# Leaving out four waits of TensorE that another wait of the same place implies

## The edit

At `scores` the wait for the q copy is dropped, because ScalarE copies q before k. Of the waits for the emptied attended values and for the subtracted scores, only one is made from unit 3 on: the first, since VectorE does the copy of unit u-3 behind the subtraction of unit u-1. At `attend` the wait for the zeroed buffers is dropped, since TensorE has made it at its start, and of the last two waits only the one for the subtracted scores is kept while there are units to score.

```diff
             def scores(g, n):
 
                 u, h, s = unit(g, n, T_LAG), half(n, T_LAG), slot(n, T_LAG, 2)
-                wait(pe, cq, u + 1)
                 wait(pe, ck, u + 1)
-                wait(pe, o_copied, u - 2)
-                wait(pe, subbed, u)
+                if u > 2:
+                    wait(pe, o_copied, u - 2)
+                else:
+                    wait(pe, subbed, u)
                 first = 0 if tslot(n, T_LAG) == 0 else 1
...
                 edge_in, windows_in = pairs * 32 + 32, pairs * 128 + 128
-                pe.wait_ge(zeroed, 1)
                 wait(pe, vw_edge[tile % 2], edge_in)
                 wait(pe, vw_ready[tile % 2], windows_in)
                 wait(pe, cp, u + 1)
-                wait(pe, o_copied, u)
-                wait(pe, subbed, at_most(unit(g, n, T_LAG), NUNITS))
+                if unit(g, n, T_LAG) <= NUNITS:
+                    wait(pe, subbed, unit(g, n, T_LAG))
+                else:
+                    wait(pe, o_copied, u)
                 for hp in range(4):
```

## The program it belongs to

```python
qkv = x @ Wqkv                       # 128 -> 3 x 1024, 16 heads of 64
q, k = l2norm(q) * qs, l2norm(k) * ksc
q = q * cos * scale + rotate_half(q) * sin * scale
k = k * cos * inv + rotate_half(k) * sin * inv
# windows of 32 queries, each against its own 32 keys and the 32 before
sim = jnp.einsum('bhwie,bhwje->bhwij', bq, bk2) * QK_SCALE
sim = jnp.where(mask, -jnp.finfo(sim.dtype).max, sim)
attn = jax.nn.softmax(sim, -1)
out = jnp.einsum('bhwij,bhwje->bhwie', attn, bv2)
x = out @ Wo + x
...
for i in range(DEPTH):               # 6
    x = attn_layer(shift_tokens(x), ...) + x
    x = ffn_layer(shift_tokens(x), ...) + x
```

## Where the time went without the edit

| what | value |
|---|---|
| time, median of 3 runs | 3523.07 us (3518.66 to 3529.74) |
| profiled execution: its own time, its span | 3525.28 us, 3523.5 us |
| TensorE matmul (PE) busy | 3241.9 us, 92% |
| TensorE weight load (PEld) busy | 2539.0 us, 72% |
| VectorE (DVE) busy | 2816.8 us, 80% |
| ScalarE (ACT) busy | 2640.4 us, 75% |
| GpSimd (POOL) busy | 2878.6 us, 82% |
| granted TensorE clock, mean | 0.983 of full speed |
| chain of work that ended last | PE 54%, DVE 19%, issue 14%, ACT 11%, POOL 2% |

### One profiled run, no edit

The page is one execution under the profiler, slowest core; times in us unless marked ns, Lnnn a source line. Parts: engine busy times, 40 slices in busy tenths (PEclk is TensorE's granted clock), DMA queues, the critical chain, the costliest instruction groups (busy, mean ns, idle before and its releaser), DMA issues.

```text
span 3523.5 us, 159255 instructions
## 1 busy us (share of the span) xinstructions
PE 3241.9 (92%) x64656; PEld 2539.0 (72%) x64656; DVE 2816.8 (80%) x6588; ACT 2640.4 (75%) x4953; POOL 2878.6 (82%) x2552
## 2 busy tenths in 40 slices
PE   3899999999998999999999999999999999999968
PEld 2677777777777777777777777777777777777735
DVE  7787888878788877888887788888788887887746
ACT  4687777777787778777877778787777777788635
POOL 4998888888888888898888889888888888898600
PEclk9999999999999999999999999999999999999989
DMA  3122322222232222232222222222232222222201
GB/s 88 51 63 67 82 74 60 71 65 63 79 80 52 78 66 63 73 83 58 75 65 64 70 78 70 55 72 63 66 81 75 62 69 64 64 74 63 70 18 39
DMA packets 170000, 235.44 MB, mean 67 GB/s; under 512 B 44486, under 2 KB 65476, under 8 KB 169284
## 3 DMA queue, kind: packets, MB, share of 16 engines
q1 hardware_dynamic: 169284, 225.30, 24.4%
HBM read 21.75 MB, written 2.10 MB: 7 GB/s over the span
## 4 chain that ended last, share of the span: by engine, by line
PE 54%; DVE 19%; issue 14%; ACT 11%; POOL 2%; ACTq 0%; DVEq 0%; DMA 0%; POOLq 0%
PE ps L464 12%; PE ps L471 11%; PE ps L586 8%; PE ps L510 7%; PE ps L549 4%; PE ps L489 4%; PE ps L522 4%; DVE t L923 3%; DVE smax L1108 3%; ACT qk L703 3%; DVE roots L949 2%; DVE dsub L1112 2%; DVE gate L1014 2%; ACT L729 2%; DVE bst L878 1%
## 5 line engine op out<-in xcount | busy, mean ns | idle before, releaser
L1196 POOL TENSOR_TENSOR qk<-qk,rot 128x512 f32<-128x512 f32 x768 | 989.5, 1288 | 135.1 <-DVE t L923 131.5
L1199 POOL TENSOR_TENSOR qk<-qk,t 128x512 f32<-128x512 f32 x768 | 985.6, 1283 | 69.3 <-DVE t L923 9.5
L923 DVE TENSOR_TENSOR t<-ps,rot 128x512 f32<-128x512 f32 x768 | 527.6, 687 | 392.7 <-ACT qk L703 382.3
L1209 POOL TENSOR_TENSOR qk<-qk,roots 128x512 f32<-128x512 f32 x768 | 791.8, 1052 | 6.6 <-DVE roots L995 6.6
L764 ACT ACTIVATE pT<-ps 128x512 f32<-128x512 f32 x384 | 229.9, 599 | 549.6 <-PE ps L471 549.6
L464 PE MATMUL ps<-wqkv_hi,xh 128*128 128x512 f32 x1152 | 567.7, 493 | 59.9 <-ACT qT L738 44.3
L932 DVE TENSOR_REDUCE roots<-sq 128x8 f32<-128x512 f32 x768 | 521.7, 679 | 0.0
L706 ACT ACTIVATE sq<-qk 128x512 f32<-128x512 f32 x768 | 485.1, 632 | 24.4
L703 ACT ACTIVATE qk<-ps 128x512 f32<-128x512 f32 x768 | 456.7, 595 | 61.6 <-PE ps L464 61.5
L471 PE MATMUL ps<-ident,qk 128*128 128x128 f32 x3072 | 462.7, 274 | 14.8 <-POOL qk L1209 11.9
L471 PEld LDWEIGHTS ps<-ident,qk 128*128 128x128 f32 x3072 | 380.1, 141 | 129.6 <-POOL qk L1209 16.6
(11 more groups left out here) (117 smaller groups left out, 6027.5 us busy)
## 6 DMA issues: line engine op xcount, KB each, us to landing
vw<-v_sb SPq DMA_DIRECT2D x1152, 128.0 KB
vw<-v_sb SPq DMA_DIRECT2D x768, 64.0 KB, 2.1
wqkv_raw<-L_ffn_Wqkv SPq DMA_DIRECT2D x36, 256.0 KB, 3.4
qk<-L_attn_X SPq DMA_DIRECT2D x16, 256.0 KB, 2.8
wo_sb<-L_ffn_Wo SPq DMA_DIRECT2D x6, 512.0 KB, 4.2
out<-t SPq DMA_DIRECT2D x8, 256.0 KB, 2.3
w_raw<-L_ffn_W SPq DMA_DIRECT2D x6, 341.0 KB, 3.1
w_sb<-L_ffn_W SPq DMA_DIRECT2D x12, 57.0 KB
```

The lines of the kernel that those rows point to most:

```text
L923: nc.vector.tensor_tensor(t2[:, s, kind, :].rearrange("p (h a d) -> p h a d", a=2, d=DH // 2), x, sin, ALU.mult).then_inc(rotated, 1)
L1196: nc.gpsimd.tensor_tensor(x, x, cos, ALU.mult).then_inc(cos_done, 1)
L1199: nc.gpsimd.tensor_tensor(y, y, t2[:, s, kind, :], ALU.add).then_inc(summed, 1)
L1209: nc.gpsimd.tensor_tensor(x, x, r, ALU.mult).then_inc(normed, 1)
```

## Timing with the edit

The kernel needs nearly the same time, 0.38% less.

The changed kernel took 3509.82 us (median of 9 runs, 3499.33 to 3513.07) against 3519.25 us for the kernel before (9 runs, 3516.13 to 3529.74). The ratio is 0.9962 with a 95% interval of 0.9949 to 0.9976: faster by 0.24 to 0.51%. The 3523.07 us from which the forecast was counted are the median of the first three of these runs of the kernel before. The two profiled executions differ by 12.3 us of span (3523.5 to 3511.2 us).

A forecast was written before the change was run, and what follows sets the result against it. TensorE, busy for 92% of the span, was taken to bound the kernel. From 3523.07 us, 4 us for attend's waits and 4 us of unexplained idle time, summed as about 7 us, gave 3516 us, within 3494 to 3531 us.

The forecast's parts named there:

- an undisturbed pair: Two waits dropped ahead of attend, undisturbed: worth 0.01 us or less, over 384 times 4 us; nothing at scores.
- attend's unexplained 11.8 us: Idle time of attend's matmuls that nothing visible explains; a third of it, 4 us, was to go.
- The rival on the fast side: Weight loads idle 160.8 us at attend, 82.4 at line 489; were waits the difference, 26 us back, 3497 us; faster: 0.30.
- More attends might meet an unfinished subtraction: TensorE arrives earlier against VectorE at attend; some 20 more meetings at 0.67 us each give 3536 us; slower: 0.10.
- The sum of about 7 us: Expected gain: 4 us for waits at attend, 4 us of unexplained idle time there, nothing at scores.
- the same: Outcome class for the whole kernel's time, neither faster nor slower, given a chance of 0.60.

## Looking back

### Why the direction was right and the reason was not

The main cause first. The change made the kernel faster by 0.38% (3519.25 to 3509.82 us) because it shortened TensorE's code, not because TensorE had fewer waits to work off. TensorE's code arrives in blocks of 16 KB, 256 instructions each. Once a layer six small loads bring the next layer's scales, and a block of code that is due in those 8 us comes late. In the kernel before, TensorE stood still at such a border four times, for 2.1 to 3.8 us, each time in the middle of attend. 765 instructions fewer moved the borders against the loads, and in the profiled execution three of the four stops went away and the fourth became shorter. This is shown from both sides: the changed kernel with 112 idle instructions (waits for a semaphore that was reached long before) at TensorE's start took 3522.07 us against 3521.73 us of the kernel before (ratio 0.9999, 0.9989 to 1.0009), and the kernel before with 104 such instructions and all its waits took 3513.2 us (0.9973, 0.9963 to 0.9983). With the six loads spread out and nothing else changed, the kernel before took 3511.93 us (0.9973, 0.9963 to 0.9982).

1. *The waits at their places are hidden, an undisturbed pair is worth 0.01 us or less, 4 us in all.* The reading was right, and even the 4 us did not show. From the start of the transposes of q and k to attend's start the median is 627 ns before and after, and the sum 292.7 and 293.1 us. With the loads of the scales spread, so that nothing stops in either kernel, the one with the four waits took 3511.93 us and the one without 3511.63 us. In the trace's records a semaphore instruction takes 51 ns and the next one mostly starts 105 to 126 ns behind it; ahead of the attend that starts at 2005.49 us the last one is recorded at 2004.58 us, while TensorE still has earlier matmuls to do.

2. *A third of attend's unexplained 11.8 us goes, since two of six waits go.* This is the step that failed, in kind and in size. The 11.8 us were not a small cost at every attend that could be divided by the number of waits: they were four stops, the longest 3.8 us, all inside attend, between two of its weight loads where no wait stands. The count and the longest stood in the list of waits (4 times, 3.8 us), and the timeline around the first would have shown a stop behind 48 of 64 matmuls. They fell to one stop of 2.5 us, by 9.3 us and not by 4.

3. *The clock was left out of the sum.* After the first stop, of 2.8 us, TensorE was granted 0.51 of its full clock, the lower of its levels, 1.2 GHz, and the feed-forward's six matmuls took 4.36 us instead of 2.84. This followed three of the four stops. In the profiled executions these matmuls became 5.0 us shorter in sum, on top of the 10.7 us by which the attends ahead of them became shorter. A stop of TensorE can cost more than its length.

4. *The rival on the fast side, 26 us out of the weight loads' idle time, did not come.* The weight loads of attend idle 151.5 us after and 161.1 us before: the difference of 9.6 us is again the stops. The rest is there with and without the four waits, so six waits that each hold up the weight loads are not what it consists of.

5. *More attends might meet an unfinished subtraction.* They did not: 105 times and 70.5 us before, 106 times and 70.9 us after.

The sum of about 7 us (its two parts, 4 us for the waits and 4 us of the unexplained time, make nearly 8) for a measured 9.4 us in the medians was thus near by luck: the first part did not show, and the second was four stops that have nothing to do with the waits. The chance of 0.60 for "the same" fits a gain of 0.38%, but it rested on waits that cost nothing, which the runs bear out to within some 3 us, and on the belief that a change that frees nothing moves nothing, which they do not.

Two things stay open. Runs without a profile show no stops, so the spread of the changed kernel's times (3499.33 to 3513.07 us) is not accounted for run by run; spreading the loads brought 3511.9 us where the sum of stops had promised 3507 or less, and of the 4.4 us that other stages took more in its trace, 2.6 us lie at the projections, for a reason that no run shows. And why the packet of instructions was held up, in three of four cases until the loads of the scales were all but over, is seen but not explained. The Trainium skill, "DMA: Bandwidth & Descriptors", section "Queues, rings and completion order", says that each DMA engine takes turns between its queues packet by packet; no run here shows when the packet was asked for, so whether that holds here can't be read from these traces. If it was asked for at the usual time, it waited up to 8.5 us longer than usual (an estimate: it began 9.5 us behind the border before its own, where 1.0 us is the median).

### What to carry to other kernels

Before a wait's cost is taken from a group's idle time, ask how many times it occurred and how long the longest was: 11.8 us over 384 places was four stops of some 3 us. In an unrolled program like this one, an edit that adds or drops instructions on TensorE moves the borders of its code blocks, and here that alone was worth 0.3 to 0.4%; a difference of that size should be tested with idle instructions at the engine's start before the edit is credited. The repair that did not hang on where the borders fell was at the other end: the burst of small loads, issued one by one and later, left no stop inside attend in either kernel's trace (3521.73 to 3511.93 us with all waits kept).

### What the runs showed of the hardware

- TensorE stopped at the border of a 16 KB block of its code (stops at distances of 86 and 173 times 256 instructions) when the packet that brings the block was late: it usually began 1.0 us after the border before (the median), at the four stops 3.8 to 9.5 us after it. In the first stop the packet took 0.96 us and the first instruction ran 1.24 us after it had landed.
- A burst of small packets (729 packets and 0.13 MB in 6.2 us, at 8 to 10% of the DMA engines' time) was enough to hold that packet up; the small share of the DMA engines' time gives no hint of it. With the six loads issued one by one no stop was left inside attend.
- A stop of 2.8 us inside otherwise busy work was followed by 3.4 us at a granted clock of 0.51; one of 3.0 us, at 894 us, was followed by a granted clock of 1.00.
